# Top-2 mixture of experts: outputs added on VectorE to gathered rows, in place of an accumulating scatter and a final copy

## The diff under test

`acc_d` and its spare rows are gone; the route stage stores x straight into the output. For each tile the output rows of its slots are gathered into `rs` (by `keep`, a copy of the tile's part of the list that the input gather uses), VectorE adds `ys` to them, and a plain indirect DMA writes them back. Padded slots have places from ROWS upward in `drop`, and the scatter's bounds check skips them. The gather of tile j waits until the scatter of tile j-1 has landed. The final copy is gone.

```
-        x2v = io["acc_d"][0:ROWS, :].rearrange("(t p) d -> t p d", p=P)
+        x2v = io["out"].rearrange("b (t p) d -> (b t) p d", p=P)
...
-                for s in range(SUB):
-                    sp.dma_start(io["acc_d"][ROWS + s * P:ROWS + (s + 1) * P, :], bo[:, :]).then_inc(spare_saved, 16)
-                sp.wait_ge(spare_saved, 16 * SUB)
...
-        def copy(eng, half):
-            eng.wait_ge(y_saved[0], 16 * SUB * ((TILES + 1) // 2))
-            eng.wait_ge(y_saved[1], 16 * SUB * (TILES // 2))
-            for c in range(half, COPIES, 2):
-                eng.dma_start(out[c], acc[c]).then_inc(copied[half], 16)
-            eng.wait_ge(copied[half], 16 * COPIES // 2)
...
-                def scatter(j, u):
-                    pool.wait_ge(y_done, SUB * (j + 1))
+                def gather_sums(j, u):
                     wait(pool, y_saved[1 - u], 16 * SUB * ((j + u) // 2))
                     pool.sem_inc(turn, 1)
+                    pool.wait_ge(places_done, j + 1)
+                    pool.sem_inc(turn, 1)
                     for s in range(SUB):
-                        pool.indirect_dma_start(out=io["acc_d"], out_offset=bass.IndirectOffsetOnAxis(ap=drop[u][:, s:s + 1], axis=0),
-                                                in_=ys[u][:, s, :], in_offset=None, compute_op=ALU.add).then_inc(y_saved[u], 16)
+                        pool.indirect_dma_start(out=rs[u][:, s, :], out_offset=None, in_=out,
+                                                in_offset=bass.IndirectOffsetOnAxis(ap=keep[u][:, s:s + 1], axis=0)).then_inc(r_here[u], 16)
+
+                def scatter(j, u):
+                    pool.wait_ge(sums_done, SUB * (j + 1))
+                    pool.sem_inc(turn, 1)
+                    for s in range(SUB):
+                        pool.indirect_dma_start(out=out, out_offset=bass.IndirectOffsetOnAxis(ap=drop[u][:, s:s + 1], axis=0),
+                                                in_=rs[u][:, s, :], in_offset=None, bounds_check=ROWS - 1, oob_is_err=False).then_inc(y_saved[u], 16)
...
                     if has(j - 1):
                         scatter(j - 1, 1 - u)
+                    gather_sums(j, u)
...
# VectorE, finish(j, u, s)
                     dve.wait_ge(y_ps, SUB * j + s + 1)
-                    if s == 0:
-                        wait(dve, y_saved[u], 16 * SUB * ((j - u) // 2))
-                        dve.tensor_copy(drop[u][:, :], cst["drop"][:, bass.ds(SUB * j, SUB)])
+                    wait(dve, sums_done, SUB * (j - 2) + s + 1)
...
+                def add(j, u):
+                    dve.wait_ge(r_here[u], 16 * SUB * ((j - u) // 2 + 1))
+                    dve.wait_ge(y_done, SUB * (j + 1))
+                    dve.sem_inc(turn_v, 1)
+                    for s in range(SUB):
+                        dve.tensor_tensor(rs[u][:, s, :], rs[u][:, s, :], ys[u][:, s, :], ALU.add).then_inc(sums_done, 1)
+
+                def places_of(j, u):
+                    wait(dve, y_saved[u], 16 * SUB * ((j - u) // 2))
+                    dve.sem_inc(turn_v, 1)
+                    dve.tensor_copy(drop[u][:, :], cst["drop"][:, bass.ds(SUB * j, SUB)])
+                    dve.tensor_copy(keep[u][:, :], cst["take"][:, bass.ds(SUB * j, SUB)]).then_inc(places_done, 1)
...
                     if has(j + 1):
                         gates(j + 1, 1 - u)
+                    if has(j - 1):
+                        add(j - 1, 1 - u)
+                    places_of(j, u)
...
+                add(TILES - 1, 0)
```

More of the change, by code:

```diff
@@ L1179, in route_block @@
         xv = io["x"].rearrange("b (t p) d -> (b t) p d", p=P)
-        x2v = io["acc_d"][0:ROWS, :].rearrange("(t p) d -> t p d", p=P)
+        x2v = io["out"].rearrange("b (t p) d -> (b t) p d", p=P)
         h2v = io["h2_d"].rearrange("(t p) w -> t p w", p=P)[:, :, 0:D]
-        h2_saved, spare_saved = [sem(f"h2_saved{i}") for i in range(4)], sem("spare_saved")
+        h2_saved = [sem(f"h2_saved{i}") for i in range(4)]
         with nc.Block() as block:
@@ L1543, in expert_block @@
         G = FB // 2
+        rs = [sb(f"rs{i}", [P, SUB, D], F32) for i in range(2)]
         take = [sb(f"take{i}", [P, SUB], U32) for i in range(2)]
+        keep = [sb(f"keep{i}", [P, SUB], U32) for i in range(2)]
+        r_here, places_done, sums_done = [sem(f"r_here{i}") for i in range(2)], sem("places_done"), sem("sums_done")
         drop = [sb(f"drop{i}", [P, SUB], U32) for i in range(2)]
-        take_done, turn = sem("take_done"), sem("turn")
+        take_done, turn, turn_v = sem("take_done"), sem("turn"), sem("turn_v")
         both_done, gate_done, gbp_done, gbr_done, sum_done = sem("both_done"), sem("gate_done"), sem("gbp_done"), sem("gbr_done"), sem("sum_done")
@@ L1565, in has @@
             return not isinstance(j, int) or 0 <= j < TILES
[L1567 to L1570, removed]
-        def copy(eng, half):
-            eng.wait_ge(y_saved[0], 16 * SUB * ((TILES + 1) // 2))
-            eng.wait_ge(y_saved[1], 16 * SUB * (TILES // 2))
-            for c in range(half, COPIES, 2):
-                eng.dma_start(out[c], acc[c]).then_inc(copied[half], 16)
-            eng.wait_ge(copied[half], 16 * COPIES // 2)
+        out = io["out"].rearrange("b l d -> (b l) d")
         assert TILES % 2 == 1
         with nc.Block() as block:
-            @block.sync
-            def _(sp):
-                copy(sp, 0)
             @block.gpsimd
@@ L1705, in _ @@
                     late(TILES - 1, s)
-                copy(act, 1)
             @block.vector
@@ L1769, in build_program @@
         io["attn_d"] = nc.dram_tensor("attn_d", (B * L * H + P, HD), F32).ap()
-        io["acc_d"] = nc.dram_tensor("acc_d", (ROWS + SUB * P, D), F32).ap()
         io["h2_d"] = nc.dram_tensor("h2_d", (B * L, HW), F32).ap()
```

## The computation

```
# x: [2, 2048, 256]; mod = (silu(c) @ wmod), six vectors sa, ca, ga, sb, cb, gb per batch
h = layernorm(x) * (1 + ca) + sa
x = x + ga * attention(h)          # 16 heads; only the 409 queries of largest norm are attended
h = layernorm(x) * (1 + cb) + sb
x = x + gb * moe(h)

def moe(x):                        # 4096 rows, 8 experts, 256 -> 1024 -> 256
    logits = xf @ router_w + router_b
    topk_w, topk_i = top_k(softmax(logits), 2); topk_w /= sum(topk_w)
    h = relu(xf @ w1[e] + b1[e]); y = h @ w2[e] + b2[e]
    return sum over the row's two experts of topk_w * y
```

## Baseline

| | before |
|---|---|
| median of the runs | 1308.6 us |
| the profiled execution, its time / its span | 1303.38 / 1301.6 us |
| 1000 to 1105 us: TensorE / VectorE / Pool busy | 103.62 / 77.91 / 48.68 us, granted clock 1.00 |
| accumulating scatter, to issue | 78 of 1.625 us |
| plain scatter in attention (L854), to issue | 96 of 0.975 us |
| VectorE, 128x256 f32 two-operand operation (L1446, L1724) | 0.42, 0.48 us |
| last accumulating scatter starts | 1281.17 us |
| copy from acc_d to the output starts; end of span | 1284.74; 1301.6 us |

### Profiler output for the unedited kernel

The page is one execution under the profiler, slowest core; times in us unless marked ns, Lnnn a source line. Parts: engine busy times, 40 slices in busy tenths (PEclk is TensorE's granted clock), DMA queues, the critical chain, the costliest instruction groups (busy, mean ns, idle before and its releaser), DMA issues. The chain is left out here.

```text
span 1301.6 us, 29526 instructions
## 1 busy us (share of the span) xinstructions
PE 1032.0 (79%) x7670; PEld 642.2 (49%) x7671; DVE 948.9 (73%) x2337; ACT 626.5 (48%) x1381; POOL 637.3 (49%) x664
## 2 busy tenths in 40 slices
PE   7997100269999999999947753499999999999991
PEld 4443100113333333333325541388888888888881
DVE  4776587988888888888628869577777777777771
ACT  2776270027777777777724420144444444444440
POOL 0788480055555565554349960234445444445431
PEclk9998555559999999999979975699999999999996
DMA  6344770021112111111039940023332322333325
GB/s 210 115 153 158 239 223 0 1 57 44 34 42 43 44 43 32 42 43 42 3 95 277 285 129 1 25 42 49 49 44 46 44 47 45 49 49 49 47 35 145
DMA packets 84386, 101.54 MB, mean 78 GB/s; under 512 B 17008, under 2 KB 71984, under 8 KB 84208
## 3 DMA queue, kind: packets, MB, share of 16 engines
q1 hardware_dynamic: 61200, 74.70, 19.4%
q0 software_dynamic: 21632, 23.11, 11.4%
q10 hardware_dynamic: 1504, 3.15, 0.8%
HBM read 62.26 MB, written 42.84 MB: 81 GB/s over the span
## 5 line engine op out<-in xcount | busy, mean ns | idle before, releaser
L899 DVE TENSOR_REDUCE attend_mxh<-attend_p_a 128x1 f32<-128x512 f32 x416 | 263.9, 685 | 57.7 <-PE attend_p_a L1030 52.7
L969 ACT ACTIVATE w<-attend_p_b 128x409 f32<-128x409 f32 x480 | 228.4, 514 | 93.9 <-PE attend_p_b L1046 90.3
L1691 ACT ACTIVATE expert_hr<-expert_p,b1t 128x256 f32<-128x256 f32 x312 | 131.0, 471 | 222.4 <-PE expert_p L1642 222.4
L1603 POOL DMA_INDIRECT acc_d<-expert_ys,expert_drop x78 | 126.8, 1625 | 211.5 <-DVE expert_ys L1724 184.0
L1656 PE MATMUL expert_p<-w,expert_hhi 128*128 x1248 | 213.6, 273 | 5.7 <-DVE expert_hlo L1749 4.8
L1642 PE MATMUL expert_p<-expert_xhi,w 128*128 128x256 f16 x1248 | 214.1, 274 | 3.3 <-DVE expert_xlo L1732 1.5
L1656 PE MATMUL expert_p<-w,expert_hlo 128*128 x624 | 170.1, 273 | 0.0
L1046 PE MATMUL attend_p_b<-attend_qt,w 98*128 98x409 bf16 x480 | 164.5, 347 | 0.0
L854 POOL DMA_INDIRECT attn_d<-attend_outs,idx x96 | 93.6, 975 | 137.6 <-DVE attend_otail L923 118.1
L1030 PE MATMUL attend_p_a<-w,attend_qt 96*128 96x512 bf16 x384 | 150.5, 395 | 1.4 <-DVE attend_mxh L899 0.8
L1656 PEld LDWEIGHTS expert_p<-w,expert_hhi 128*128 128x128 f16 x1248 | 121.8, 98 | 28.6 <-issue 11.6
(11 more groups left out here) (299 smaller groups left out, 1702.5 us busy)
## 6 DMA issues: line engine op xcount, KB each, us to landing
q_d<-project_q SPq DMA_DIRECT2D x32, 256.0 KB, 2.2
w<-in_L_ffn_w SPq DMA_DIRECT2D x16, 512.0 KB, 4.4
route_wraw<-in_L_ffn_w SPq DMA_DIRECT2D x16, 512.0 KB, 5.0
k_d<-project_k SPq DMA_DIRECT2D x48, 128.0 KB
w<-k_d SPq DMA_DIRECT2D x32, 192.0 KB, 3.0
x<-in_L_attn_x SPq DMA_DIRECT2D x8, 512.0 KB, 10.0
attn_d<-zero SPq DMA_DIRECT2D x8, 512.0 KB, 5.3
w<-k_d SPq DMA_DIRECT2D x32, 128.0 KB, 3.2
```

The costliest lines, as they stand in the source:

```text
L899: dve.tensor_reduce(mxh[:, c, k:k + 1], chunk_bank(a)[:, :], AX, ALU.max).then_inc(a_done, 1)
L969: act.activation(prob[:, j, :], tile_bank(j)[:, 0:TOP], ACT.Exp, scale=SCALE).then_inc(prob_done, 1)
L1603: pool.indirect_dma_start(out=io["acc_d"], out_offset=bass.IndirectOffsetOnAxis(ap=drop[u][:, s:s + 1], axis=0), in_=ys[u][:, s, :], in_of ...
L1691: act.activation(hr[g % 2][:, f, :], p_1[g][:, f, :], ACT.Relu, bias=cst["b1t"][:, bass.ds(e * FB + 2 * g + f, 1)], scale=1.0 / WSCALE).th ...
```

## Timing with the edit

New time over old: 1.0044, so close to no change.

The changed kernel took 1309.92 us (median of 42 runs) against 1303.82 us of the kernel before (42 runs): ratio 1.0044, 95% interval [1.0034, 1.0055]. It is a little slower, by about 6 us, within 2%.

The account below looks back on a forecast made before the run. TensorE was taken to bound the expert stage at 11.3 us per tile; a ring trip of 11.8 us loses 19 us, the end and spare stores win 10, net 9 us slower: 1318 us, range 1297 to 1352 us.

Parts of the forecast that it names:

- TensorE sets the pace, and nothing hangs on the scatter's landing: Expert stage: TensorE is busy 103.6 of 105 us, scatters start 11.3 us apart, and only the scatters' order hangs on them.
- a ring: Through the output: scatter of tile j-1, landing, gather of tile j's output rows, landing, VectorE's add, next scatter; 11.8 us.
- Its terms (0.97, 4.2, 0.75, 4.2 and 1.2 us): Per trip: start after a semaphore 0.97, two scatters 4.2, restart after landing 0.75, two gathers 4.2, two adds with waits 1.2 us.
- the step to 11.8 us: From the stated sum of 11.4 us the trip was put at 11.8 us, so 0.5 us over 37 tiles, 19 us lost.
- the forecast's own figure for a trip under 11.3 us: If the ring's trip stays under TensorE's 11.3 us per tile, the kernel takes 1299 us.
- the median of the gathers' row: Landing on Pool's queue: the second of two indirect DMAs lands 2.9 us after its start, taken for scatters and gathers.
- VectorE gets fuller by about 1.5 us per tile: Expert stage: VectorE is fuller by about 1.5 us per tile, which its waits can just take up.
- The end wins 9 us: Behind the last tile: the copy's 17 us go, about 8 us of scatter, landing, gather and add come, 9 us won.
- The stores of spare rows: The two stores of spare rows, which go, are worth 1 us at most.
- The feared case: Bounds-checked scatter takes 1.6 us, lands after 3.6 us; trip 12.7 us, 42 us lost, 1350 us; slower by over 2%: 0.29.

## Looking back

### Why the prediction was right and wrong

The outcome stated first: removing the final copy won 15 us, and what took the place of the accumulating scatter cost 21 us, so that the kernel is 0.44% slower [0.34%, 0.55%]. With the copy alone removed and the accumulating scatter kept, the kernel took 1290.6 us beside 1305.8 us. With the gather of the output rows freed from waiting for the scatter before it, all work else kept, the changed kernel fell to 1287.4 us, 23 us less. So the cost is that wait and what stands behind it in Pool's program, not the amount of work. Each of the two runs has only 4 executions: by their intervals the 15 us are 8 to 22 us, the 21 us 14 to 28 us and the 23 us 18 to 29 us. The profiled executions show 13 of the 21 us and 18 of the 23 us.

The forecast was 1318 us, 9 us over a starting time of 1308.6 us (three runs). The median of 42 is 1303.8 us, the change measured is 6 us. That 9 and 6 us are near each other is in part luck, as the points show.

- TensorE sets the pace, and nothing hangs on the scatter's landing: right for the kernel before. Its tile takes 11.2 to 11.3 us, and TensorE was busy 422.65 of 430 us.
- The change closes a ring, said the forecast: a tile's scatter must land before the output rows of the next tile are gathered, those must land before the adds, and then comes the next scatter. A trip takes 11.8 us against TensorE's 11.3 us, and 19 us are lost. The ring is there, but this is the step that failed, by its size. Its terms (0.97, 4.2, 0.75, 4.2 and 1.2 us) add up to 11.3 us and not 11.4 us, and no term stood behind the step to 11.8 us. The traces have 10.7 to 11.0 us for a trip in which nothing else holds Pool or VectorE up and nothing lands late: 0.93 us to the scatters, 3.8 to 4.0 us for both to land, 0.94 us to the gathers, 4.1 us for both to land, 0.94 us for the adds. By that the ring alone would have cost nothing, and the forecast's own figure for a trip under 11.3 us was 1299 us. Measured were 12 us lost over 38 tiles (433.9 against 421.7 us), 0.32 us a tile, and not in every tile: most steps kept to TensorE's 11.1 to 11.4 us, and ten paid.
- Overlooked, and what the loss hung on: Pool takes its instructions in the order of its program, so the input gather of a later tile stood behind the scatter's landing and the gather of sums. It had landed 3.4 to 5.1 us ahead of TensorE's transposes before the change and 0 to 1.4 us ahead after it. TensorE's new idle time, 11.4 us in 11 waits, ended each time with such a landing. Issued whole in the scatter's wait, the input gather came in time but put 1.0 us into the ring, and the kernel stayed at 1310.6 us. With half of it in each of the two waits the kernel took 1301.1 us, 8 us less than the changed one, and 9 of the stage's 12 us were back. So there are two loops through the same queue with little slack in either, and any late landing shows.
- Overlooked too: landings are not all alike. The forecast took the median of the gathers' row, 2.9 us from the start of an issue. It holds for full tiles (2.8 us). The same row had a maximum of 4.4 us, and such landings come back at the same tiles in every run: 13, 17, 24, 28, 33, 36, 37 and 38, whose second halves are wholly or mostly empty slots. In the changed kernel the second input gather landed there after 3.6 to 4.2 us, and eight of the ten long steps lead to these tiles. A scatter landed 2.1 to 2.6 us after the start of its second issue, sooner than the 2.9 us of the forecast.
- VectorE gets fuller by about 1.5 us per tile, which its waits can just take up: right, though it is 1.0 us (two adds 0.84 us, one copy 0.16 us). With the ring cut and VectorE's work kept, TensorE was busy 426.5 of 430 us, more than before the change.
- The end wins 9 us, 17 us of copy less some 8 us of serial work: right, 8.0 us (25.9 to 17.9 us from TensorE's last matmul to the end). The stores of spare rows, put at 1 us at most, were worth 0.35 us.
- The feared case, an expensive bounds-checked scatter of 1.6 us and 1350 us in all, did not come: it took 1.05 us to issue (median), and the accumulating one 1.62 us with or without the check.

On what the waiting costs there is the Trainium skill, "DMA: Bandwidth & Descriptors", section "Anatomy of one DMA — SWDGE (gpsimd) path": a fixed part of some 2 us, mostly the confirmation of the last write, plus bytes over 436 GB/s, for 128 KB an estimate of 2.3 us. The scatters agree with it: those of full tiles mostly landed after 2.4 us, and those of the three empty tiles, which wrote no row at all, still after 2.07 to 2.16 us. The gathers' 2.7 to 4.2 us lie above it. That the profile's issue time ends before the data have moved is stated in the Trainium skill, "Perfetto Trace Analysis", section "DMA Instruction — SWDGE (GPSIMD)", and the trace agrees: 1.0 us of issue, landing 1 to 3 us after its end.

Open: what in the empty slots makes a gather land late (all of them read row 0; no run gave them other rows), and what Pool's pauses of some 2 us are, one or two in the stage of every kernel with the gather of sums. And the profiled execution of the changed kernel is 5.8 us faster than its median; whether those 5.8 us are more late landings in the stage, no trace shows.

### What to carry to other kernels

An accumulating scatter may be dear to issue and still be free, because nothing waits for it; a read, add and write-back of the same rows makes each tile wait for the one before, with two landings in each trip, here 10.5 to 12.8 us against a tile of 11.3 us. Add up such a trip once with the median landings and once with the longest ones of the row, compare both with the tile's time, and look at what else the queue holds behind its waits: a prefetch there loses its slack. When a change bundles a gain (no copy) with a new dependency, price the gain alone: here it was to be had without the ring, 1290.6 us. And look at tiles that hold nothing: three of the 39 tiles here have only empty slots, and each still takes a tile's time.

### What the runs showed of the hardware that was not expected

- An indirect DMA of 128 rows of 1 KB took Pool 1.0 us plain (medians 0.95 to 1.05 us), in either direction and with the bounds check, and 1.6 us with accumulation.
- A scatter to memory landed sooner (2.1 to 2.6 us from the start of its second issue) than a gather of the same size (2.7 to 4.2 us).
- Input gathers whose 128 slots were all or mostly empty, and so read one and the same row, landed 3.5 to 4.4 us after their start, those of full tiles after 2.7 to 3.4 us, at the same tiles in all seven profiled kernels. A scatter of which the bounds check skipped every row still took 2.07 to 2.16 us to report its landing.
- From the landing to the start of the next indirect DMA on Pool it took 0.94 us, and 0.93 us from the end of VectorE's last add.
- With a third of the matmuls TensorE was busy 58 of 105 us at a granted clock of 0.77, between its levels of 1.2 and 2.4 GHz; with the full work it had 1.00.
